# An image's own tile transposed with its tail on both halves of the partitions, and main and tail kept in one buffer

## What was changed

The tail is transposed twice: channels 64 to 191 first, which puts the tail on partitions 64 to 127, and then channels 128 to 191 over partitions 0 to 63 of the same columns. Main and tail become the two halves of one buffer, so that ScalarE copies both with one instruction and rounds both with one; the two normalizing instructions stay two. VectorE's subtraction for the tail reads and writes partitions 64 to 127 alone, where before it read 0 to 63 and wrote 64 to 127. The group mask's rows for the tail are repeated, so that scale and shift are there on both halves.

```diff
-        x1T_main = [sb(f"x1T_main{r}", [P, LONGEST, P]) for r in range(T_RING)]
-        x1T_tail = [sb(f"x1T_tail{r}", [TAIL, LONGEST, P]) for r in range(T_RING)]
-        x1n_hi = sb("x1n_hi", [P, LONGEST * P], F32R)
+        x1T = [sb(f"x1T{r}", [P, 2, LONGEST * P]) for r in range(T_RING)]
+        x1n = sb("x1n", [P, 2, LONGEST * P], F32R)
         x1n_lo = sb("x1n_lo", [P, LONGEST * P], F32R)
-        x1n_tail = sb("x1n_tail", [P, LONGEST * P], F32R)
...
                 nc.tensor.transpose(misc_ps[:, 0:P], x1[:, 0, 0:P], ident[:])
+                nc.tensor.transpose(misc_ps[:, P:2 * P], x1[:, 0, C - P:C], ident[:])
                 nc.tensor.transpose(misc_ps[0:TAIL, P:2 * P], x1[:, 0, P:C], ident[:]).then_inc(x1T_written, 1)
...
-                hi, lo, tail = x1n_hi[:, tokens], x1n_lo[:, tokens], x1n_tail[:, tokens]
+                hi, lo, tail = x1n[:, 0, tokens], x1n_lo[:, tokens], x1n[:, 1, tokens]
...
-                nc.scalar.activation(x1T_main[q % T_RING][:, n, :], misc_ps[:, 0:P], ACT.Identity)
-                nc.scalar.activation(x1T_tail[q % T_RING][:, n, :], misc_ps[0:TAIL, P:2 * P], ACT.Identity).then_inc(x1T_ready, 1)
+                nc.scalar.activation(x1T[q % T_RING][:, :, P * n:P * n + P],
+                                     misc_ps[:, 0:2 * P].rearrange("p (g q) -> p g q", g=2),
+                                     ACT.Identity).then_inc(x1T_ready, 1)
...
-                for g, values in enumerate((x1T_main[q % T_RING], x1T_tail[q % T_RING])):
-                    rows = values.shape[0]
-                    last = nc.scalar.activation(values[:, n, :], values[:, n, :], ACT.Identity,
-                                                bias=shift2[0:rows, g:g + 1], scale=rstd2[0:rows, g:g + 1])
+                for g in range(2):
+                    values = x1T[q % T_RING][:, g, P * n:P * n + P]
+                    last = nc.scalar.activation(values, values, ACT.Identity,
+                                                bias=shift2[:, g:g + 1], scale=rstd2[:, g:g + 1])
...
-                nc.scalar.activation(x1n_hi[:, 0:P * count], main, ACT.Identity)
-                nc.scalar.activation(x1n_tail[0:TAIL, 0:P * count], tail, ACT.Identity).then_inc(hi_ready, 1)
+                nc.scalar.activation(x1n[:, :, 0:P * count], x1T[q % T_RING][:, :, 0:P * count],
+                                     ACT.Identity).then_inc(hi_ready, 1)
...
-                nc.vector.tensor_tensor(x1n_lo[:, cols], main, x1n_hi[:, cols].bitcast(F32), ALU.subtract)
-                nc.vector.tensor_tensor(x1n_tail[TAIL:P, cols], tail, x1n_tail[0:TAIL, cols].bitcast(F32),
-                                        ALU.subtract).then_inc(lo_ready, 1)
+                values = x1T[q % T_RING]
+                nc.vector.tensor_tensor(x1n_lo[:, cols], values[:, 0, cols], x1n[:, 0, cols].bitcast(F32), ALU.subtract)
+                nc.vector.tensor_tensor(x1n[TAIL:P, 1, cols], values[TAIL:P, 1, cols],
+                                        x1n[TAIL:P, 1, cols].bitcast(F32), ALU.subtract).then_inc(lo_ready, 1)
...
     mask[:C] = (group[:, None] == np.arange(GROUPS)[None, :]) / (per_group * H * W)
+    mask[C:] = mask[P:C]
```

More of the change, by code:

```diff
@@ L561, in high @@
                 act.wait_ge(lif1_done, units_before[q])
-                main = x1T_main[q % T_RING][:, 0:count, :].rearrange("p n q -> p (n q)")
-                tail = x1T_tail[q % T_RING][:, 0:count, :].rearrange("p n q -> p (n q)")
-                nc.scalar.activation(x1n_hi[:, 0:P * count], main, ACT.Identity)
-                nc.scalar.activation(x1n_tail[0:TAIL, 0:P * count], tail, ACT.Identity).then_inc(hi_ready, 1)
+                nc.scalar.activation(x1n[:, :, 0:P * count], x1T[q % T_RING][:, :, 0:P * count],
+                                     ACT.Identity).then_inc(hi_ready, 1)
             def potential_inputs(q, unit):
@@ L722, in low @@
                 dve.wait_ge(hi_ready, q + 1)
-                main = x1T_main[q % T_RING][:].rearrange("p n q -> p (n q)")[:, cols]
-                tail = x1T_tail[q % T_RING][:].rearrange("p n q -> p (n q)")[:, cols]
-                nc.vector.tensor_tensor(x1n_lo[:, cols], main, x1n_hi[:, cols].bitcast(F32), ALU.subtract)
-                nc.vector.tensor_tensor(x1n_tail[TAIL:P, cols], tail, x1n_tail[0:TAIL, cols].bitcast(F32),
-                                        ALU.subtract).then_inc(lo_ready, 1)
+                values = x1T[q % T_RING]
+                nc.vector.tensor_tensor(x1n_lo[:, cols], values[:, 0, cols], x1n[:, 0, cols].bitcast(F32), ALU.subtract)
+                nc.vector.tensor_tensor(x1n[TAIL:P, 1, cols], values[TAIL:P, 1, cols],
+                                        x1n[TAIL:P, 1, cols].bitcast(F32), ALU.subtract).then_inc(lo_ready, 1)
             def compare_logits(i):
```

## The computation

```python
def reference(x, ...):                      # x: (32, 32, 32, 192) f32
    x = x + _L0_conv_ref(_gn(x), ...)       # 4 experts, top 2, gelu
    x = x + _L1_conv_ref(_gn(x), ...)       # two spiking layers, 192 -> 768 -> 192
    return x
...
    def _gn(v, G=32, eps=1e-05):            # over rows, columns and the 6 channels of a group
        ...
        return ((g - m) / jnp.sqrt(s + eps)).reshape(v.shape)

    def _L1_conv_ref(x, W1, b1, W2, b2):
        def lif_multistep(x):               # the state v runs along the images
            def step(v, xt):
                v = v + (xt - (v - V_RESET)) / TAU      # TAU 2, V_RESET 0
                s = heaviside(v - V_TH)                 # V_TH 1
                v = V_RESET * s_d + v * (1.0 - s_d)
                return (v, s)
        ...
        h = jnp.einsum('tbnd,hd->tbnh', x, W1) + b1
        s1 = lif_multistep(h)
        y = jnp.einsum('tbnh,dh->tbnd', s1, W2) + b2
        return lif_multistep(y)
```

## The kernel as it stood

| | before |
|---|---|
| time, median of 3 (us) | 601.13 (600.78 to 603.05) |
| profiled execution, span of the slowest core (us) | 601.0 |
| spans of the eight cores (us) | 593.2 to 601.0 |
| TensorE matmuls busy | 558.7 us, 93% |
| VectorE busy | 546.2 us, 91% |
| ScalarE busy | 367.3 us, 61% |
| GpSimd busy | 310.6 us, 52% |
| granted TensorE clock, slowest core, mean | 0.976 |

### Profiler output for the unedited kernel

One profiled execution on the slowest core, in us unless ns is written; L12 is line 12 of the kernel. 1 busy time (PEld: TensorE's weight loads), 2 busy tenths in 40 slices (PEclk: granted clock), 3 DMA queues, 4 the chain that ended last, 5 costly groups with the idle time before them and its releaser, 6 DMA issues.

```text
span 601.0 us, 12033 instructions; the slowest of 8 cores (593.2 to 601.0 us)
## 1 busy us (share of the span) xinstructions
PE 558.7 (93%) x3614; PEld 535.9 (89%) x3614; DVE 546.2 (91%) x1863; ACT 367.3 (61%) x976; POOL 310.6 (52%) x492
## 2 busy tenths in 40 slices
PE   6779999999999999999989999999999999999985
PEld 6779998998989899898989899898989989899884
DVE  7558899999999999999999999999999999979875
ACT  2547764756767475766657476666747666675621
POOL 1337753666545355664535566554546665455410
PEclk8979999999999999999999999999999999999968
DMA  8913333333133343413333342323434331121000
GB/s 203 244 49 107 106 105 107 119 106 94 36 97 118 105 121 105 117 51 79 100 105 119 106 118 71 85 72 105 120 106 119 93 94 42 52 67 61 7 8 20
DMA packets 15739, 56.15 MB, mean 93 GB/s; under 512 B 2743, under 2 KB 8252, under 8 KB 12604
## 3 DMA queue, kind: packets, MB, share of 16 engines
q1 hardware_dynamic: 15676, 55.40, 32.4%
HBM read 52.25 MB, written 3.15 MB: 92 GB/s over the span
## 4 chain that ended last, share of the span: by engine, by line
issue 39%; POOL 35%; POOLq 13%; PE 5%; SPq 3%; DMA 2%; DVE 2%; ACT 0%; DVEq 0%; ACTq 0%
POOL mixed L978 21%; POOLq L942 13%; POOL halves L989 6%; POOL halves L992 5%; DMA xT<-x_cols 2%; PE f_ps L424 2%; SPq L310 2%; POOL shift L964 1%; POOL shift L956 1%; PE lif_ps L439 1%; PE t_ps L447 1%; SPq L299 0%; POOL w_parts L972 0%; SPq L289 0%; DVE bn L636 0%
## 5 line engine op out<-in xcount | busy, mean ns | idle before, releaser
L978 POOL TENSOR_TENSOR mixed<-gelu,mixed 128x192 f32<-128x192 f32 x256 | 136.6, 566 | 15.7 <-DVE mixed L788 15.3
L339 PE MATMUL f_ps<-fc_w,xT 96*128 96x196 f32 x512 | 128.9, 332 | 9.2 <-ACT gelu L510 7.2
L379 PE MATMUL f_ps<-fc_main,hT_main 128*128 128x192 f32 x512 | 130.6, 336 | 3.2 <-DVE x L801 2.9
L962 POOL TENSOR_TENSOR rstd<-var,minus_half 128x2 f32<-128x2 f32 x32 | 27.6, 864 | 202.0 <-DVE var L718 202.0
L341 PE MATMUL f_ps<-fc_w,xT 97*128 97x196 f32 x512 | 126.9, 328 | 0.0
L380 PE MATMUL f_ps<-fc_tail,hT_tail 68*128 68x192 f32 x512 | 126.4, 328 | 0.0
L339 PEld LDWEIGHTS f_ps<-fc_w,xT 96*128 96x128 f32 x512 | 89.4, 190 | 14.4 <-ACT gelu L510 12.1
L379 PEld LDWEIGHTS f_ps<-fc_main,hT_main 128*128 128x128 f32 x512 | 85.5, 191 | 6.9 <-issue 6.1
L380 PEld LDWEIGHTS f_ps<-fc_tail,hT_tail 68*128 68x128 f32 x512 | 91.6, 192 | 0.0
L341 PEld LDWEIGHTS f_ps<-fc_w,xT 97*128 97x128 f32 x512 | 91.0, 189 | 0.0
L636 DVE BATCH_NORM_STATS2 bn<-xT 96x6 f32<-96x512 f32 x128 | 79.8, 675 | 7.4 <-DMA xT<-x_cols 7.4
(11 more groups left out here) (108 smaller groups left out, 1166.6 us busy)
## 6 DMA issues: line engine op xcount, KB each, us to landing
xT<-x_cols SPq DMA_DIRECT2D x32, 768.0 KB, 7.4
xs<-x_rows SPq DMA_DIRECT2D x32, 768.0 KB, 4.7
out<-result SPq DMA_DIRECT2D x32, 96.0 KB, 4.3
w_raw<-w_t SPq DMA_DIRECT2D x1, 576.0 KB
u<-w_t SPq DMA_DIRECT2D x1, 384.0 KB
u<-w_t SPq DMA_DIRECT2D x2, 192.0 KB
fc_w<-fc_cat SPq DMA_DIRECT2D x2, 73.5 KB
fc_main<-fc_rows SPq DMA_DIRECT2D x1, 96.0 KB
```

Source lines behind the costliest of these rows:

```text
L339: nc.tensor.matmul(f1_out[p % 2][:, a, :], cols[0:CUT, 0, tile], fc1_w[0:CUT, 0, :], start=True, stop=False)
L379: nc.tensor.matmul(f2_out[p % 2][:, a, :], hT_main[:, tile], fc2_main[:], start=True, stop=False)
L978: last = nc.gpsimd.tensor_tensor(mixed[i % 2][:, j, 0:C].rearrange("p (e u) -> p e u", e=E), gelu[i % 2][:, j, :].rearrange("p (e u) -> p ...
```

## Forecast, written ahead of the run

The prediction took TensorE and VectorE to bound the kernel together, in turns. From 601.1 us it added 0.8 us for the transpose and took off 0.5 us for the subtraction near the end: about 601.4 us, 8 times in 10 within 598.8 to 604.4 us.

## Timing with the edit

Run time went down by 0.82%.

The changed kernel takes 596.57 us (median of 4 runs, 595.34 to 597.38), the kernel before 602.09 us beside it. The ratio is 0.9918, with a 95% interval of 0.9893 to 0.9943: faster by 0.8%, or 5.5 us. The forecast was 601.4 us, within 598.8 to 604.4 us.

A forecast was written before the change was run, and what follows sets the result against it.

The forecast's parts named there:

- bound the steady stretch in turns: Steady state: TensorE and VectorE, 93% and 91% busy, take turns in a chain; VectorE waits 0.56 us for TensorE's second product.
- the merged instructions: ScalarE, each image: one copy and one rounding fewer, about 0.2 us an image, worth nothing in steady state.
- the tail's own partitions: VectorE's tail subtraction, 1.13 us in steady state: reading the tail from its own partitions saves nothing.
- the third transpose: TensorE, each image: about 0.11 us, 32 times, 3.5 us if all on the path; counted as 0.5 to 1 us.
- the price of GpSimd's company: VectorE's subtractions: 128 columns took 0.29 us with GpSimd idle, 1.14 us beside its addition; the shift across partitions isn't the price.
- The subtraction at 570.11 us: Near the end: ScalarE's rounding about 0.15 us earlier may let VectorE's subtraction pass ahead of GpSimd's addition, worth 0.5 to 0.9 us.

## Afterwards

### Why the prediction was wrong

The main cause of the 5.5 us: near the end, VectorE's subtraction of the low part got ahead of a GpSimd addition that had come first until then, TensorE's pause shrank from 1.86 to 0.72 us, and the granted clock stayed at 1.00 where it had fallen to 0.50. On the slowest core this is worth 4.2 us. A kernel that differs from the one before only in a wait that makes the addition come second took 597.47 us against 602.39 us. The changed kernel with that order undone, by one rounding more of 0.4 us, took 600.94 us.

Point by point:

- The forecast held that VectorE and TensorE bound the steady stretch in turns, so that neither the merged instructions nor the tail's own partitions gain anything there. That was right. From the first to the last matmul of that stretch both kernels took 457.1 us on their slowest core, and the tail's subtraction kept its 1.13 us.
- It put the third transpose at a cost of 0.5 to 1 us, which was too much. It cost nothing in the steady stretch: with this transpose alone that stretch took 456.6 to 456.9 us over the eight cores, against 456.7 to 457.1 us. In the changed kernel TensorE was busy 424.56 instead of 422.06 us of the 440 us from 80 to 520 us, and the added time went into its waits.
- It held that a long subtraction is the price of GpSimd's company, not of the shift across partitions. That was right. The same 128-column form took 0.28 us started 0.16 us ahead of the addition, 1.14 us started 0.01 us behind it, and the tail's form 1.13 us in the steady stretch with the shift and without it. The Trainium skill, "SBUF — State Buffer", section "SBUF: two separate sides", says that a VectorE instruction with two SBUF inputs and a GpSimd instruction that reads SBUF lock a shared pair of ports, and that the one that starts first keeps it for the whole instruction. The traces of the end agree as far as VectorE goes: a subtraction of 128 columns that came second took 1.00 to 1.15 us, which is 0.28 us of its own and most of the addition's 1.01 us. Recorded starts a few hundredths of a microsecond apart don't always tell who comes first, though: in the steady stretch the first subtraction is recorded 0.05 us behind an addition and took 0.41 us all the same, while the addition took 1.32 us.
- "The subtraction at 570.11 us may then pass ahead of the addition, worth 0.5 to 0.9 us": this is the step that failed, and in its size: 0.5 us stood for it in the sum, and it brought 4.2 us on the slowest core. That the subtraction goes first came true on all eight cores, and TensorE's pause shrank by 1.1 us; what the forecast left out is what stood behind that pause. The clock's fall was in the profile of the kernel before (0.71 as a mean from 575 us on) and was taken as given, not as the consequence of the 1.86 us pause at 573 us. From its last steady spiking matmul to its end, core 7, the slowest in both, took 66.8 us before and 62.6 us after. In the kernel before, the two cores that kept the clock took 63.5 and 63.7 us there; after, the seven that kept it took 62.3 to 62.6 us. So the order is worth about 1.0 us, and the clock about 3.2 us. It is 4.0 us up to the last matmul of the spiking layer's first product (56.0 less 52.0 us), and 0.7 us of them are lost again behind it, where the clock falls in any case. Dummy matmuls, whose result nobody reads, turn the clock alone: with 8 of them added to fill the pause, and the old order, the kernel took 598.72 us; with 5 taken from the changed kernel, and the new order, 600.18 us instead of 596.57 us.
- The rest, 1.4 of the 5.6 us between the two profiled executions, lies ahead of the first spiking matmul (77.1 us before, 75.7 us after). That time differs by 5.9 and 4.2 us among the cores of these two executions, and no run shows that the change has a part in it.

The Trainium skill, "TensorE: Matmul & The Clock Gate", section "HAM oscillation — how this bites in real kernels", describes this: a wait between stretches of matmuls lets the gate fall back, and the next stretch runs at half rate. The traces agree, with 0.50 behind the pause of 1.86 us and 24 dummy instructions in 4.02 instead of 2.84 us.

Either part of the change alone turns the order. With ScalarE's merged copy and rounding alone the kernel took 598.15 us, with the third transpose alone 599.89 us, and in both the subtraction was first on all eight cores. The merged rounding ends earlier; the transpose puts the residual, and the addition behind it, later. Whether the latter kernel is slower than the former isn't shown, as the intervals of their ratios (0.9933 to 0.9982 and 0.9912 to 0.9957) overlap. That the changed kernel with the order undone stays 1.7 us below the kernel before, is left open; its end took as long as in the kernel before (66.9 and 66.8 us on the slowest cores). Cores also differ by up to 7 us in when their first spiking matmul starts, and the slowest core sets the time, so a difference of 1 us between two of these kernels isn't to be read closely.

### What to carry to other kernels

Where a granted clock below 1.00 stands in a profile, look at the pause of TensorE just ahead of it and at what ended it, and price a change there with the matmuls that follow at either clock. A pair of VectorE and GpSimd instructions that start within 0.1 us of one another can be a switch: look for it with start times and lengths, since a shift of 0.1 us ahead of it turned it here. The gain was had nearly whole by a wait that fixes the order (597.47 us), and for the larger part by dummy matmuls that fill the pause (598.72 us), without a change that happens to shift things (596.57 us).

### What the runs showed of the hardware

- The clock's fall isn't the same on every core for the same pause. Behind 1.85 to 1.86 us it fell on six of eight cores before, behind 1.87 us on all eight with the order undone, behind 1.84 us on seven of eight with 5 dummy matmuls less. Behind 0.72 us it fell on one of eight in the changed kernel, behind 0.78 us on two of eight with the third transpose alone, behind 0.74 us on none with the merged instructions alone, and on none behind 0.31 us or no pause. In these executions it is thus a matter of odds, and more so in the time of the slowest of eight cores.
- Near the end GpSimd's addition over 128x384 elements took 1.00 to 1.06 us whether it came first or second, and VectorE's subtraction 0.28 or 1.14 us: there it was VectorE that paid for the overlap. In the steady stretch both paid: the tail's subtraction took 1.13 us, and the addition beside the first subtraction 1.32 us, the longest of this row of the kernel before (duration in ns: least, median, most).

```profile
L989 POOL TENSOR_TENSOR halves<-x x64: 988/1007/1322, 43.4 to 570.1; 128x384 f32<-128x384 f32 x64
```

- A third transpose 0.11 us behind the second took 0.11 us of TensorE's sequence although each lasts 0.27 us, and 32 of them alone left the steady stretch at 456.6 to 456.9 us (456.7 to 457.1 us without them).
